# Householder step of a 256x256 tridiagonalization: next column from -z/tau, squared norm from the dots product, narrow moving operands

**Profiler page.** One profiled execution on the slowest core, in us unless ns is written; L12 is line 12 of the kernel. 1 busy time (PEld: TensorE's weight loads), 2 busy tenths in 40 slices (PEclk: granted clock), 3 DMA queues, 4 the chain that ended last, 5 costly groups with the idle time before them and its releaser, 6 DMA issues. The chain is left out here.

```text
span 2869.0 us, 46857 instructions
## 1 busy us (share of the span) xinstructions
PE 1963.0 (68%) x12720; PEld 1716.9 (60%) x12720; DVE 2076.7 (72%) x12407; ACT 821.5 (29%) x3204; POOL 255.2 (9%) x367
## 2 busy tenths in 40 slices
PE   6888888888888885000000221777988989989997
PEld 6888888888888885000000120666777867878776
DVE  6778777788888888998988998675446355354453
ACT  1222222222222223000000000552544544444434
POOL 0000000000000000422222300121001010010010
PEclk9999999999999997555555565888999999999999
DMA  0000000000000001000000000110000000000000
GB/s 26 1 2 1 1 2 1 1 2 1 2 1 2 2 2 50 0 0 1 0 1 1 1 1 0 51 51 23 12 4 15 0 15 15 0 15 15 0 7 7
DMA packets 23058, 23.69 MB, mean 8 GB/s; under 512 B 1584, under 2 KB 19664, under 8 KB 22736
## 3 DMA queue, kind: packets, MB, share of 16 engines
q1 hardware_dynamic: 20304, 13.15, 1.6%
q0 software_dynamic: 2560, 8.39, 0.9%
HBM read 13.15 MB, written 8.39 MB: 8 GB/s over the span
## 5 line engine op out<-in xcount | busy, mean ns | idle before, releaser
L273 PE MATMUL bank<-const 128*128 128x128 f32 x3936 | 526.3, 275 | 0.0
L273 PEld LDWEIGHTS bank<-const 128*128 128x128 f32 x3936 | 482.5, 192 | 0.2
L697 DVE SCALAR_TENSOR_TENSOR q<-rec,nb,q 128x14 f32<-128x14 f32 (+1 forms) x1270 | 276.3, 256 | 0.3
L1440 ACT ACTIVATE gate<-bank,gbias 128x128 f32<-128x128 f32 (+3 forms) x576 | 208.4, 432 | 180.9 <-PE bank L1395 134.2
L693 DVE RECIPROCAL rec<-q 128x14 f32<-128x14 f32 (+1 forms) x1270 | 247.3, 236 | 11.8 <-DVE q L697 1.4
L804 PE MATMUL bank<-tq,const 128*128 128x1 f32 x2 | 0.6, 364 | 367.3 <-DVEq L884 367.3
L804 PEld LDWEIGHTS bank<-tq,const 128*128 128x128 f32 x2 | 0.5, 314 | 367.3 <-DVEq L884 367.3
L348 ACT ACTIVATE nrm<-nx,tiny 128x1 f32<-128x1 f32 x256 | 75.4, 294 | 419.5 <-DVE nx L410 419.5
L295 PE MATMUL bank<-xx,const 128*128 128x128 f32 x512 | 118.3, 313 | 108.2 <-DVE xx L470 104.7
L313 PE MATMUL bank<-R,A 128*128 128x128 f32 x1280 | 186.7, 277 | 4.0 <-DVE A L478 3.6
L1381 PE MATMUL bank<-hcur,WihT 128*128 128x128 f32 (+2 forms) x768 | 182.1, 399 | 0.0
(11 more groups left out here) (369 smaller groups left out, 4699.0 us busy)
## 6 DMA issues: line engine op xcount, KB each, us to landing
xnext<-in_x SPq DMA_DIRECT2D x16, 256.0 KB, 3.4
x_scratch<-x1out POOLq DMA_DIRECT2D x16, 256.0 KB, 3.6
xin<-x_scratch SPq DMA_DIRECT2D x16, 256.0 KB, 2.7
out<-yout POOLq DMA_DIRECT2D x16, 256.0 KB, 2.8
const<-in_consts SPq DMA_DIRECT2D x1, 1495.5 KB, 6.2
adjN<-in_adj SPq DMA_DIRECT2D x1, 256.0 KB, 6.7
wqkv<-in_L_gnn_Wqkv SPq DMA_DIRECT2D x1, 192.0 KB, 7.4
W<-in_L_gnn_W SPq DMA_DIRECT2D x2, 64.0 KB, 3.0
```

Of the source, the lines that this page charges most:

```text
L273: mm(banks[7][:, 0, 0:P], ones, ident1, start=True, stop=True)
L697: done[side] = ch.mark(v.scalar_tensor_tensor(q[:, r, 0:points], rec[:, side, 0:points], nb2[:, max(r, r + side):max(r, r + side) + 1], q[ ...
L1440: A_(gate[g][k][:, 0:width_], fl(banks[4 * g + k])[:, 0:width_], ACT.Tanh if k == G_ else ACT.Sigmoid, bias=gbias[:, (p - 1) * GATES + k:( ...
```

**Old kernel.**

| what | us |
| --- | --- |
| median of 3 runs | 2871.02 |
| the profiled execution's span | 2869.0 |
| TensorE matmul busy in the span | 1963.0 |
| VectorE busy in the span | 2076.7 |
| TensorE matmul busy, of the 280 us from 60 to 340 | 245.37 |
| VectorE busy, of the same 280 us | 223.17 |
| ScalarE busy, of the same 280 us | 69.69 |

**Reference program.**

```python
deg = jnp.sum(A, axis=0) + jnp.sum(A, axis=1) - jnp.diagonal(A)
d_inv_sqrt = jnp.where(deg > 0, jax.lax.rsqrt(deg), 0.0)
L = jnp.diag(deg) - A
L_norm = d_inv_sqrt[:, None] * L * d_inv_sqrt[None, :]
_, U = jnp.linalg.eigh(L_norm)
agg = jnp.einsum('mn,bnd->bmd', U.T, features)
...
```

**Change tried.** The step is rewritten. The separate `squares` matmul is gone: the squared norm and x's head are read from the dots product, whose moving operand now also holds x and e. `keep_warm` issues 1 and 2 matmuls per two-tile step, 3 and 2 per lone step. Au no longer stands between the products and the matmul for the sums: TensorE multiplies u (broadcast) with the pair zr directly. The next column is uA times xa minus z/tau, with a LIFT of 1e-11 on the column's head. The moving operands are cut to the columns that are used: A times (x, e) moves 2 columns instead of 128, the dots 2 + w (w is 0 to 30), the sums 2 instead of 128. The copies of nbeta and of the stats on ScalarE are gone, and the last step (k = 255) is not run. The degree's root gets one Newton step, once.

```diff
-                            def squares():
-                                pe.wait_ge(h_xx, k + 1)
-                                mm(pS[:, own], ones, xx[:, own], start=True, stop=True).then_inc(h_s, 1)
...
-                            pe.wait_ge(h_e, k + 1)
-                            squares()
-                            x_dots()
+                            pe.wait_ge(h_x, k + 1)
+                            for t in tiles:
+                                last = mm(dots[:, 0, XC - w:P], R[:, t, XC:EC].broadcast_to([P, P]), R[:, t, XC:PC + w],
+                                          start=(t == tiles[0]), stop=(t == tiles[-1]))
+                            last.then_inc(h_D, 1)
...
-                                    last = mm(pZ[:, u, 0:PC], A[:, t, u * P:(u + 1) * P], R[:, t, 0:PC],
+                                    last = mm(pZ[:, u, XC:PC], A[:, t, u * P:(u + 1) * P], R[:, t, XC:PC],
                                               start=(t == tiles[0]), stop=(t == tiles[-1]))
                             last.then_inc(h_z, 1)
-                            keep_warm(6 if lone else 3)
-
-                            pe.wait_ge(h_q, k + 1)
-                            mm(pG[:, own], ones, Qp[:, own], start=True, stop=True).then_inc(h_g, 1)
-                            keep_warm(3 if lone else 3)
+                            keep_warm(3 if lone else 1)
+
+                            pe.wait_ge(h_u, k + 1)
+                            pe.wait_ge(h_r, k + 1)
+                            for t in tiles:
+                                last = mm(pG[:, 0:2], R[:, t, PC + w + 1:PC + w + 2].broadcast_to([P, P]), zr[:, t, :],
+                                          start=(t == tiles[0]), stop=(t == tiles[-1]))
+                            last.then_inc(h_g, 1)
+                            keep_warm(2)
...
+                            dve.wait_ge(h_D, k + 1)
+                            v.tensor_copy(nx[:, :], dots[:, 0, XC - w:PC - w]).then_inc(h_n2, 1)
...
+                            if lone:
+                                take_zr().then_inc(h_r, 1)
                             dve.wait_ge(h_nrm, k + 1)
                             i_inv = ch.mark(v.reciprocal(inv[:, :], nrm[:, :]))
                             i_nrms = ch.mark(v.tensor_tensor(nrms[:, :], nrm[:, :], sgn[:, :], ALU.mult))
...
                             i_tau = ch.mark(scaled(tau, n2s[:, :], inv[:, :], nrms[:, :]))
...
                             scaled(u, e, tau, x).then_inc(h_u, 1)
...
+                            i_om2 = ch.mark(v.scalar_tensor_tensor(om2[:, :], tau, x0, n2, ALU.add, ALU.mult))
+                            i_rtau = ch.mark(v.reciprocal(rtau[:, :], tau))
+                            ch.reach(i_om2)
+                            i_bR = ch.mark(v.reciprocal(bR[:, :], om2[:, :]))
+                            if not lone:
+                                take_zr().then_inc(h_r, 1)
+                            dve.wait_ge(h_r, k + 1)
+                            ch.reach(i_rtau)
+                            i_zs = ch.mark(v.scalar_tensor_tensor(zs[:, here], z, rtau[:, :], below_h, ALU.mult, ALU.mult))
+                            ch.reach(i_bR)
+                            dve.wait_ge(h_u, k + 1)
+                            i_uA = ch.mark(v.scalar_tensor_tensor(uA[:, here], u, bR[:, :], below_h, ALU.mult, ALU.mult))
+                            i_nb = ch.mark(v.tensor_scalar(nbeta, bR[:, :], tau, -1.0, ALU.mult, ALU.mult))
                             i_Au = ch.mark(scaled(Au[:, here], r, tau, z))
...
+                            i_zx = ch.mark(v.scalar_tensor_tensor(zx[:, here], next_e, -LIFT, zs[:, here], ALU.mult, ALU.add))
                             ch.reach(i_Au)
...
+                            v.tensor_scalar(p, Au[:, here], nbeta, None, ALU.mult).then_inc(h_p, 1)
+                            dve.wait_ge(h_g, k + 1)
+                            xa, ur = pG[:, 0:1], pG[:, 1:2]
+                            ch.reach(i_zx)
+                            if k + 1 < LAST:
+                                scaled(x, uA[:, here], xa, zx[:, here], ALU.subtract).then_inc(h_x, 1)
```

More of the change, by code:

```diff
@@ L135, in build @@
         dis = sb("dis", [P, T2])
+        root = sb("root", [P, T2])
         pos = sb("pos", [P, T2])
@@ L180, in _ @@
                 act.wait_ge(s_a, 1)
-                nc.scalar.activation(deg[:, :], deg[:, :], ACT.Sqrt).then_inc(s_a, 1)
+                nc.scalar.activation(root[:, :], deg[:, :], ACT.Sqrt).then_inc(s_a, 1)
             @block.vector
@@ L200, in _ @@
                 dve.wait_ge(s_a, 2)
-                ch.link(v.reciprocal(dis[:, :], deg[:, :]))
+                ch.link(v.reciprocal(dis[:, :], root[:, :]))
+                ch.link(v.tensor_tensor(root[:, :], dis[:, :], dis[:, :], ALU.mult))
+                ch.link(v.tensor_tensor(root[:, :], root[:, :], deg[:, :], ALU.mult))
+                ch.link(v.tensor_scalar(root[:, :], root[:, :], -0.5, 1.5, ALU.mult, ALU.add))
+                ch.link(v.tensor_tensor(dis[:, :], dis[:, :], root[:, :], ALU.mult))
                 ch.link(v.tensor_tensor(dis[:, :], dis[:, :], pos[:, :], ALU.mult))
@@ L219, in _ @@
                 dve.wait_ge(s_rk, 1)
-        LEAD = 126
-        XC, EC, PC = LEAD, LEAD + 1, LEAD + 2
-        WIDE = max(LEAD, 2)
+        XC, EC, PC = 126, 127, 128
+        LIFT = 1e-11
         R = sb("R", [P, T2, PC + 2 * PANEL])
@@ L240, in build @@
         uA = sb("uA", [P, T2])
[L241 to L245, removed]
+        zs = sb("zs", [P, T2])
+        zx = sb("zx", [P, T2])
         nx = sb("nx", [P, 2])
         n2, x0 = nx[:, 0:1], nx[:, 1:2]
-        gsum = sb("gsum", [P, 2])
         kept = sb("kept", [P, N, 2])
@@ L251, in build @@
         flip = sb("flip", [P, N])
-        nrm, half_n2, sgn, n2s, nrms, inv, om, hh1, hh, rtau, bR, k2, nbeta = (sb(n, [P, 1]) for n in
-            ("nrm", "half_n2", "sgn", "n2s", "nrms", "inv", "om", "hh1", "hh", "rtau", "bR", "k2", "nbeta"))
+        nrm, sgn, n2s, nrms, inv, om2, rtau, bR, ua, k2 = (sb(n, [P, 1]) for n in
+            ("nrm", "sgn", "n2s", "nrms", "inv", "om2", "rtau", "bR", "ua", "k2"))
         PHASES = ((0, (0, 1)), (P, (1,)))
         BLOCKS = P // PANEL
+        LAST = N - 1
         with nc.Block() as block:
[L257 to L260, removed]
+            h_x, h_e, h_D, h_n2, h_z, h_nrm, h_u, h_r, h_g, h_p, h_pe, h_w, h_T, h_Tc, h_dl, h_A, h_step, h_end = (
+                sem(n) for n in ("x_ready", "unit_ready", "dots_ready", "norm2_ready", "Ax_ready", "norm_ready", "u_ready", "zr_ready", "sums_ready",
+                "p_ready", "u_kept", "w_ready", "panel_turned", "panel_copied", "update_ready", "A_updated", "step_dve", "end_dve"))
             dots = banks[0][:, :, :]
@@ L263, in build, with steps_of @@
             pG = banks[2][:, 0, :]
-            pS = banks[6][:, 0, :]
             pPe, pPd, pDelta = banks[3], banks[4], banks[5]
+            def steps_of(first, blk):
+                return [j for j in range(PANEL) if blk * PANEL + first + j < LAST]
             @block.tensor
@@ L276, in _ @@
                     lone = len(tiles) == 1
-                    own = slice(0, SQ) if LEAD else slice(2 * tiles[0], SQ)
                     for blk in range(BLOCKS):
-                        for j in range(PANEL):
+                        for j in steps_of(first, blk):
                             k = blk * PANEL + (first + j)
                             w = 2 * j
[L282 to L291, removed]
-                            def squares():
-                                pe.wait_ge(h_xx, k + 1)
-                                mm(pS[:, own], ones, xx[:, own], start=True, stop=True).then_inc(h_s, 1)
+                            pe.wait_ge(h_e, k + 1)
                             if j:
-                                pe.wait_ge(h_e, k + 1)
                                 pe.wait_ge(h_p, k)
@@ L312, in _ @@
                                 for t in tiles:
-                                    last = mm(pZ[:, u, 0:PC], A[:, t, u * P:(u + 1) * P], R[:, t, 0:PC],
+                                    last = mm(pZ[:, u, XC:PC], A[:, t, u * P:(u + 1) * P], R[:, t, XC:PC],
                                               start=(t == tiles[0]), stop=(t == tiles[-1]))
                             last.then_inc(h_z, 1)
-                            keep_warm(6 if lone else 3)
-                            pe.wait_ge(h_q, k + 1)
-                            mm(pG[:, own], ones, Qp[:, own], start=True, stop=True).then_inc(h_g, 1)
-                            keep_warm(3 if lone else 3)
-                        pe.wait_ge(h_p, blk * PANEL + (first + PANEL))
-                        pe.wait_ge(h_w, blk * PANEL + (first + PANEL))
-                        pe.wait_ge(h_pe, blk * PANEL + (first + PANEL))
+                            keep_warm(3 if lone else 1)
[6 more added lines that the diff above has]
+                            keep_warm(2)
```

(72 more changed lines are left out.)

62 lines of the change are left out of this document (11 added, 51 removed).

**Effect.** The kernel now needs 4.4% more time.

The change made the kernel slower: 2999.06 us (median of 4 runs, 2996.68 to 3000.72) against 2870.8 us, a ratio of 1.0443, 95% interval 1.0428 to 1.0458.

A forecast was written before the change was run, and what follows sets the result against it. The prediction took one chain of short dependent operations, no engine's load, to bound each step; 128 times 0.55 us and 127 times 0.85 us, about 178 us off 2870.8 us, gave 2695 us, range 2650 to 2900 us.

The forecast's parts named there:

- the likeliest case: In the loop of 256 steps: TensorE's clock holds and the kernel takes 2695 us, range 2650 to 2900 us.
- the clock's fall: TensorE at 1.2 GHz, passes twice as long: two-tile step about 5.4 us, lone 4.1, kernel near 3040; three chances in ten.
- The sum of the chain: Gain over the loop: 128 times 0.55 us and 127 times 0.85 us, about 178 us.
- The two-tile terms: The two stretches of a two-tile step, x to u and u to the next x: 4.25 to about 3.7 us.
- x to u: First stretch of a two-tile step: from 2.53 to 2.25 us, as the squares product leaves and matmuls with A start earlier.
- u to the next x: Second stretch of a two-tile step: from 1.72 to 1.45 us, as Au, Qp and a reduction drop out.
- The lone term: Lone step from 3.94 to about 3.1 us, 0.85 less: zr taken during the root, less VectorE work behind u.
- The narrow operands buy little: TensorE passes in a step: four of 30 columns last 0.53 us, four of 128 columns 0.61; weight loading sets the pace.

**Why the prediction was wrong: the likeliest case kept TensorE's high clock.**

**The main cause of the outcome.** The moving operands of 2 to 32 columns cost TensorE its 2.4 GHz level. Weight loads took 333 ns instead of 192, a pass (one matmul record with its weight load) 0.22 us instead of 0.11, a two-tile step (the first 128 steps, with both row tiles alive) 5.16 us instead of 4.25, and their phase 126.3 us more. With the operands alone put back at 128 columns, all else as changed, the kernel took 2769.85 us against 2999.06, and the loads 194 ns. The same cut on the old step, without the rewrite, took it from 2872 to 3060.13 us.

**The step that failed.** The prediction's likeliest case was that TensorE's clock holds (2695 us, range 2650 to 2900), so that a chain of short operations and no engine's load sets a step; it gave the clock's fall three chances in ten. The clock did not hold (loads of 333 ns), and TensorE's queue set the step, busy for 279.80 of 280 us. The fall was named as the strongest way to the other side and priced near 3040 us; the doubled passes were the right mechanism, and the 5.4 us for a two-tile step (measured 5.16) and the 4.1 us for a lone one (on the last tile alone; 3.94) were about 0.2 us too long. It said that most of the streamed columns go, but did not count them: each two-tile step had 28 passes of 128 columns and was left with 6, each lone step had 26 and was left with 10. The single row on the clock that it looked at was from behind the loop and told nothing of narrow passes.

**What told the causes apart.** Neither the number of matmuls nor TensorE's busy share holds the clock. With wide operands and spare matmuls of 2 columns, TensorE was busy for 58.72 of 60 us in the lone phase at a granted 0.50 (weight loads of 333 ns), and the kernel took 2851.15 us, as with no spare matmul at all (2850.55). With narrow operands and the same number of spare matmuls at 256 columns, the lone phase was at 1.00 (loads of 187 to 191 ns). With narrow operands and more spare matmuls of 128 columns, the lone phase rose too, but the two-tile phase did not, and the kernel took 3091.58 us. So in the lone phase it took both the narrow operands and the fewer spare matmuls to lose the clock: either one put back was enough. The Trainium skill, "TensorE: Matmul & The Clock Gate", section "What's actually happening", says that the level is set by how busy the engine has been; here the trace agrees only if busy is not read as the profile's busy share.

**Why the slow clock cost what it did.** At the low level TensorE's queue set the step: 24 and 18 passes of 0.22 us. The spare matmuls stood in it and no longer kept the clock up; without them, clock still low, the kernel took 2900.52 us. The lone phase gained nothing and lost nothing (518.2 us against 519.1): the gain of the rewritten chain was spent on the passes.

**The sum of the chain.** The gain of the rewrite was 178 us in the prediction, 102 us (2871.87 - 2769.85) when run with wide operands. The two-tile terms were right: x to u 2.25 us predicted and 2.19 measured, u to the next x 1.45 and 1.49. The lone term was mis-sized: 3.1 us predicted, 3.58 measured as the mean of the steps within the panels, 0.37 us less than before and not 0.85, which over 119 such steps is 57 of the 76 us that are missing. From u to the next x it gained 0.39 us, because VectorE starts these ten operations one every 0.13 us although many don't depend on each other. From x to the next u it gained 0.03 us: the norm came 0.19 us earlier without the squares product, but u came 0.16 us later behind the norm (1.28 us, not 1.12). Zr (A times the pair, corrected by the panel), which the prediction wanted taken while the root runs, stands there in VectorE's queue ahead of the reciprocal of the root: the root was done at 853.83 us, the reciprocal started at 854.14. That is read from the rows and was not tested alone; in the run that forms x ahead of nbeta, Au and p, where zr is also taken behind tau, u came 1.16 us behind the norm. Forming x first brought it forward by 0.25 us but put the norm 0.46 us further behind it, and the kernel got slower (2764.72 against 2755.66 us).

Of the rest, about 6 us are two-tile steps, whose gain was 0.50 us in the mean and not 0.55, and about 17 us are the last steps of the panels with the update of A, where the sum let a panel's last step gain like any other. They gained nothing: 6.91 us in the kernel before and 7.14 with wide operands in the two-tile phase, 5.55 and 6.23 in the lone one (means, from norm to norm). These come to 80 us; about 4 of them were won back, most by the last step that is not run. At the panels' ends a part is the clock: with wide operands one of the two-tile ends took 9.47 us where the others took about 6.8. More spare matmuls removed such falls and gave 5.3 us. The remainder was not separated.

**The narrow operands buy little: right in size.** In lone steps at the high clock they took the old step from 3.94 to 3.83 us, 12 us over the phase, because a narrow pass ends sooner (VectorE waited 0.35 us for the squares instead of 0.46) though it starts at the same pace of 0.11 us. On the rewritten step, with the same number of spare matmuls, the mean was 3.56 us with narrow operands and 3.58 with wide ones. So there was little to win for the clock that was risked.

**The best version.** Wide operands, zr ahead of u in two-tile steps, and, in lone steps and at the panels' ends, two more spare matmuls each took 2750.34 us, a ratio of 0.958 (0.9564 to 0.9596) to the kernel before.

**What to carry to other kernels.**

In a chain of small matmuls, price the columns before trimming them: ask what the engine's clock will be without them, and read the time of one weight load (192 or 333 ns here) as the test. If the clock is lost anyway, drop the spare matmuls, for at the low level they were only load here (2999.06 to 2900.52 us); and make no cut that leaves the kernel near the edge, where one kernel took 2885 to 2976 us. On VectorE, count operations and not only dependences: operations that depend on nothing still stand in the queue, and one that waits holds up those behind it. And measure a step at the same place of the panel on both sides, for steps that grow through a panel (3.64 to 3.82 us here) hide or feign a gain.

**What the runs showed of the hardware.**

- A record of the granted clock can be wrong from the start. It read 1.00 from 60 to 340 us in the changed kernel, and for the whole loop in the one without spare matmuls, while weight loads took 333 ns as they did at a recorded 0.50. The Trainium skill, the same page, section "Seeing it yourself", warns that such clock events have been seen to be unreliable; the traces agree.
- Passes of 2 to 30 columns start no closer together than those of 128: about 0.11 us apart at the high level and 0.22 us at the low one. Their busy share looks much the same on the page (46.38 of 60 us with spare matmuls of 2 columns, 46.80 with 128, from 120 to 180 us). What they save is the end: VectorE waited 0.35 us for a narrow pair and 0.46 us for a wide one.
- Between the two levels a kernel can wander: with only the products wide the granted clock was 0.65, 0.86 and 0.50 in three windows of one execution.
